# Stage boundaries taken tile by tile in a chain of graph and feed-forward layers

**Profiler page.** How to read it: one execution, slowest core, us unless ns; L and a number is a source line. 1 busy time by engine, 2 the same in 40 slices (tenths; PEclk the granted TensorE clock), 3 DMA queues, 4 the chain that set the end, 5 groups by cost and what they waited for, 6 DMA issues and landing times.

```text
span 1439.4 us, 21609 instructions
## 1 busy us (share of the span) xinstructions
PE 1337.9 (93%) x7960; PEld 1163.3 (81%) x7960; DVE 1003.5 (70%) x1663; ACT 624.8 (43%) x786; POOL 222.6 (15%) x160
## 2 busy tenths in 40 slices
PE   6799999987899999987888999999999999999986
PEld 4499999864689999976676789889888888988765
DVE  7888888858687888855855666556556656656554
ACT  2256655444356665543433443343343333333421
POOL 0033444421034344430000000000000000002000
PEclk9999999999999999999989999999999999999998
DMA  9465556543266556633323444544534544544600
GB/s 346 137 209 178 168 181 205 172 109 108 81 192 203 163 165 194 193 110 110 120 93 140 168 146 172 192 146 164 200 146 156 201 152 151 202 150 141 210 21 22
DMA packets 103718, 227.32 MB, mean 158 GB/s; under 512 B 16688, under 2 KB 34672, under 8 KB 103684
## 3 DMA queue, kind: packets, MB, share of 16 engines
q1 hardware_dynamic: 74940, 196.37, 38.9%
q10 hardware_dynamic: 18808, 27.85, 6.3%
q0 software_dynamic: 9936, 2.66, 2.0%
HBM read 216.56 MB, written 10.29 MB: 158 GB/s over the span
## 4 chain that ended last, share of the span: by engine, by line
PE 58%; DVE 25%; issue 9%; ACT 5%; DMA 2%; DVEq 1%; ACTq 0%; SPq 0%
PE bank L411 57%; DVE w_lo L1115 6%; DVE hid_lo L1115 2%; ACT w_hi L849 2%; DVE h_lo L1115 2%; DVE neg_b L1255 1%; DVE scores_b L1203 1%; DVE scores_b L1205 1%; DVE same L1226 1%; DMA w_in<-L_gnn_W 1%; ACT z_b L917 1%; DVE scores_b L1121 1%; DVE spare L1121 1%; ACT neg_b L849 1%; PE bank L502 1%
## 5 line engine op out<-in xcount | busy, mean ns | idle before, releaser
L1115 DVE TENSOR_TENSOR w_lo<-w_in,w_hi 128x2304 fp32r<-128x2304 f32 (+4 forms) x162 | 396.3, 2477 | 89.9 <-ACT w_hi L849 89.8
L849 ACT ACTIVATE w_hi<-w_in 128x2304 fp32r<-128x2304 f32 (+4 forms) x162 | 327.9, 2062 | 245.7 <-PE bank L411 204.4
L411 PE MATMUL bank<-w_hi,xT_hi 128*128 128x384 f32 (+3 forms) x942 | 323.8, 344 | 9.1 <-DVE xT_lo L1115 7.4
L411 PE MATMUL bank<-w_lo,xT_hi 128*128 128x384 f32 (+3 forms) x942 | 309.9, 341 | 0.0
L411 PE MATMUL bank<-w_hi,hid_hi 128*128 128x512 f32 (+2 forms) x858 | 295.3, 344 | 10.1 <-DVE hid_lo L1115 6.9
L411 PE MATMUL bank<-w_lo,hid_hi 128*128 128x512 f32 (+2 forms) x858 | 273.0, 339 | 0.0
L411 PE MATMUL bank<-w_hi,xT_lo 128*128 128x384 f32 (+3 forms) x942 | 247.5, 341 | 0.0
L411 PE MATMUL bank<-w_hi,hid_lo 128*128 128x512 f32 (+2 forms) x858 | 225.9, 340 | 0.0
L411 PEld LDWEIGHTS bank<-w_hi,xT_hi 128*128 128x128 f32 (+1 forms) x942 | 179.1, 190 | 36.1 <-issue 8.8
L411 PEld LDWEIGHTS bank<-w_hi,hid_hi 128*128 128x128 f32 (+1 forms) x858 | 163.3, 190 | 46.9 <-DVE hid_lo L1115 7.2
L411 PEld LDWEIGHTS bank<-w_lo,xT_hi 128*128 128x128 f32 (+1 forms) x942 | 179.0, 190 | 13.8
(11 more groups left out here) (226 smaller groups left out, 1551.0 us busy)
## 6 DMA issues: line engine op xcount, KB each, us to landing
w_in<-L_gnn_W_rel SPq DMA_DIRECT2D x68, 1152.0 KB, 5.7
w_in<-L_gnn_W SPq DMA_DIRECT2D x66, 1152.0 KB, 5.6
table<-zrow SPq DMA_DIRECT2D x1, 9216.0 KB, 36.6
scores_b<-table ACTq DMA_DIRECT2D x34, 256.0 KB, 3.0
a_bc<-L_gnn_a_src ACTq DMA_DIRECT2D x18, 384.0 KB, 3.6
a_bc<-L_gnn_a_dst ACTq DMA_DIRECT2D x18, 384.0 KB, 4.7
key_row<-key_rows SPq DMA_DIRECT2D x15, 256.0 KB, 3.3
w_in<-ffn_out SPq DMA_DIRECT2D x4, 864.0 KB, 6.4
```

What stands on the lines that cost most here:

```text
L411: return pe.matmul(out, lhsT, rhs, start=start, stop=stop, **kw)
L849: act.activation(out, ps, func, **kw).then_inc(mark, 1)
L1115: return dve.tensor_tensor(out, a, b, op)
```

**Old kernel.**

| what | before |
|---|---|
| median time | 1436.43 us |
| profiled execution's own time | 1441.33 us |
| its span | 1439.4 us |
| TensorE matmul busy | 1337.9 us (93%) |
| VectorE busy | 1003.5 us (70%) |
| ScalarE busy | 624.8 us (43%) |
| zero multiplications among the matmuls | 87.7 us, 372 of them, 386 ns each |
| chain that ended last | PE 58%, DVE 25%, issue 9%, ACT 5%, DMA 2% |

**Reference program.**

```
x = x + L0_gnn(_layernorm(x), ...)   # GAT, 8 heads, then a second GAT of one head
x = x + L0_ffn(_layernorm(x), ...)   # FFN0: 768 -> 96 -> 768, first six rows by gated atoms
x = x + L1_gnn(_layernorm(x), ...)   # GAT again, other weights
x = x + L1_ffn(_layernorm(x), ...)   # FFN1: 768 -> 512 -> 768 -> 768, normalised, gamma and beta
x = x + L2_gnn(_layernorm(x), ...)   # GCN: (x @ W), then a weighted sum over neighbours
x = x + L2_ffn(_layernorm(x), ...)   # FFN2: 8 experts, the best one only
x = x + L3_gnn(_layernorm(x), ...)   # 34 relations (mean over neighbours @ W_rel), then a GCN
x = x + L3_ffn(_layernorm(x), ...)   # FFN3: 8 experts, the best two

def gat_conv(x, src, dst, W, a_src, a_dst, b, heads, out_ch):
    h = (x @ W).reshape(n, heads, out_ch)
    e = leaky_relu(alpha_src[src] + alpha_dst[dst], 0.2)      # alpha_* = h . a_*
    alpha = softmax of e over the edges of each dst
    return segment_sum(h[src] * alpha, dst) + b               # elu follows, then the second GAT
```

**Patch.**

- At the boundaries, the tiles go through one after the other: tile 0 is scaled, transposed (into two banks of its own, three blocks each), rounded and multiplied; tile 1 is transposed behind the fourth of the six blocks of tile 0's products (`of_tile`). FFN0 and FFN1, whose products need both tiles at once, wait with `of_both`.
- The GCN's sums over neighbours run by source tile: both outputs take source tile 0 first, then source tile 1.
- In the last head of a GAT, the second weight is rounded where other heads round the next head's first weight, into the half that the last `up` left; its chain of exponentials and roundings goes third by third (`kept`, `negative`, `exponential`, `unit`, `rounded`, `remainder`), and `down_last` begins with the first third. The weight halves of the layers change places (`half_of`, `layer`, `1 - layer`).
- `plus_beta` of FFN1 stands earlier, and the rounding of FFN2's weight later than the GCN's tiles. FFN2's gating is done per tile, the routers move behind products.
- `load_key` is issued by ScalarE instead of SyncE. The numbers of zero multiplications change (11 to 4 + 2, 16 to 9 + 2, 22 + 21 to 3 + 2, 26 to 8, and others).

```diff
-            def transposed(i, b=4, n=(0, 0)):
-                for m in range(M):
-                    idle(b, n[m])
-                    pe.wait_ge(ln_xn, 2 * i + m + 1)
-                    for j in range(3):
...
+            def turn_tile(i, m, n=0):
+                idle(TURNED[i][m][0], n)
+                pe.wait_ge(ln_xn, 2 * i + m + 1)
+                for half in range(2):
+                    for k in range(3):
+                        last = pe.transpose(bank[TURNED[i][m][half]][:, k * P:(k + 1) * P],
+                                            xn[:, m, (3 * half + k) * P:(3 * half + k + 1) * P], ident[:, :])
+                    last.then_inc(ln_t, 1)
+
+            def of_tile(i, m):
+                def ready(k):
+                    if m == 0 and k % 3 == 0:
+                        pe.wait_ge(ln_low, 4 * i + k // 3 + 1)
+                    if m == 1 and k == 0:
+                        pe.wait_ge(ln_low, 4 * i + 4)
+                    if m == 0 and k == 4 and i > 0:
+                        turn_tile(i, 1)
+                return ready
...
                 def down_last(h, n):
-                    for _ in range(26):
+                    for _ in range(8):
                         mm(bank[1][:, :], zero[:, 0:P], zero[:, :], False, False, skip_group_check=True)
+                    weights(n)
                     for j in range(3):
                         pe.wait_ge(hid_low, (h + HEADS * layer) * 3 + j + 1)
-                    weights(n)
-                    for m, (b, c0_, c1, o) in SUMMED:
-                        for k in range(K):
...
+                        if j == 1:
+                            continue
+                        for m, (b, c0_, c1, o) in SUMMED:
+                            for k in ((0, 1) if j == 0 else (2, 3, 4, 5)):
...
-                idle(4, 8)
                 pe.wait_ge(e_cntT_low, 1)
-                pe.wait_ge(g_low, 2 * s + 2)
-                for m in range(M):
-                    nodes(m, NODE_BANKS, [part(cntT_hi, ...) for sm in range(M)], of_h).then_inc(g_out, 1)
+                for sm in range(M):
+                    idle(AGG_BANKS[1][0][0], 0 if sm else 2)
+                    pe.wait_ge(g_low, 2 * s + sm + 1)
+                    for m in range(M):
...
             # ScalarE, one head
-                    if not last_head:
-                        high(h * 2 + (n0 + 2), h * 2 + (c0 + 3), 0, parts=(0,))
+                    high(h * 2 + (n0 + 2), h * 2 + (c0 + 3), layer, parts=(0,))
                     attend(u, ahead)
...
-                    if last_head:
-                        high(n2, h * 2 + (c0 + 4), 1)
...
             # ScalarE, between FFN1 and the GCN
             high_chunk(C_GCN2)
-            deviation(0, 0, 1, 1)
-            high_chunk(C_FFN2)
-            transposed(4)
+            for m in range(M):
+                deviation(m, m)
+                evict_tile(4, m)
+            high_chunk(C_FFN2)
             # ScalarE, between FFN2 and the relations
             for m in range(M):
...
                     keep(outb[:, m, o:o + c1 - c0], bank[b][:, c0:c1], f_act[2])
-            deviation(0, 1)
-            transposed(6)
+                if m == 0:
+                    deviation(0)
+            evict_tile(6, 0)
+            deviation(1)
+            evict_tile(6, 1)
             # VectorE
-            def both(stream):
...
+            def boundary(i, stream, bias=None, after_first=lambda: None):
+                step(stream(0))
+                stats_of(0)
+                step(stream(1))
+                scaled(0)
+                stats_of(1)
+                low_tile(i, 0)
+                after_first()
+                scaled(1)
+                low_tile(i, 1)
+                if bias is not None:
+                    biased(bias)
...
             # VectorE, FFN1
+            dve.wait_ge(ld_mid, LD_MID[1])
+            plus_beta()
             low_chunk(C_FFN1 + 2)
...
             low_chunk(C_GCN2)
-            dve.wait_ge(ld_mid, LD_MID[1])
-            plus_beta()
             for m in range(M):
                 dve.wait_ge(*((f_mm[1], 4) if m == 0 else (w_used, used(C_FFN1 + 2))))
                 step(affine_out(m, True))
-                normalise(m)
+                stats_of(m)
+                scaled(m)
+                low_tile(4, m)
```

More of the change, by code:

```diff
@@ L442, in idle, with of_both, ready @@
                     mm(bank[b][:, :], zero[:, 0:P], zero[:, :])
-            def transposed(i, b=4, n=(0, 0)):
-                for m in range(M):
-                    idle(b, n[m])
-                    pe.wait_ge(ln_xn, 2 * i + m + 1)
-                    for j in range(3):
[L450 to L454, removed]
+            def turn_tile(i, m, n=0):
[15 more added lines that the diff above has]
+                return ready
+            def of_both(i):
+                def ready(k):
+                    if k % 3 == 0:
+                        pe.wait_ge(ln_low, 4 * i + 3 + k // 3)
+                return ready
             def pair(mark, before, k):
@@ L459, in pair, with nodes @@
                     pe.wait_ge(mark, before + k // 2 + 1)
-            def nodes(m, banks, lhs, rhs, mark=None, before=0):
+            def nodes(m, banks, lhs, rhs, ready=lambda k: None):
                 n = len(lhs)
                 for k in range(n):
-                    if mark is not None:
-                        pair(mark, before, k)
+                    ready(k)
                     last = mm3([(bank[b][:, c0:c1], rhs(k, o, o + c1 - c0)) for (b, c0, c1, o) in banks[m]],
                                lhs[k], k == 0, k == n - 1)
[L469 to L478, removed]
                 return last
@@ L523, in up @@
                                 pe.wait_ge(w_low[k // 3], n + 1)
-                            if m == 0 and first:
-                                pair(ln_low, 6 * layer, k)
-                            last = mm3([(bank[banks[j]][:, 0:HALF], part(w_hi, w_lo, slice(0, P), 0, k, slice(j * HALF, (j + 1) * HALF)))
+                            if first:
+                                of_tile(2 * layer, m)(k)
+                            last = mm3([(bank[banks[j]][:, 0:HALF], part(w_hi, w_lo, slice(0, P), layer, k, slice(j * HALF, (j + 1) * HALF)))
                                         for j in range(2)],
@@ L539, in down @@
                             pe.wait_ge(w_low[k // 3], n + 1)
-                        last = mm3([(bank[b][:, c0_:c1], of_w(1)(k, o, o + c1 - c0_)) for (b, c0_, c1, o) in SUM_BANKS[m]],
+                        last = mm3([(bank[b][:, c0_:c1], of_w(1 - layer)(k, o, o + c1 - c0_)) for (b, c0_, c1, o) in SUM_BANKS[m]],
                                    part(hid_hi, hid_lo, slice(0, P), k, slice(m * P, (m + 1) * P)), False,
@@ L658, in _, with columns @@
             nodes(0, NODE_BANKS, [hid0[0]] + [(ZT[0][:, d * P:(d + 1) * P], ZT[1][:, d * P:(d + 1) * P]) for d in range(ATOMS)],
-                  of_w(1, FH + 1)).then_inc(f_mm[0], 1)
+                  of_w(0, FH + 1)).then_inc(f_mm[0], 1)
             pe.wait_ge(e_cntT_low, 1)
-            nodes(1, NODE_BANKS, [hid0[1]], of_w(1, FH + 1)).then_inc(w_used, 1)
-            transposed(2, n=(16, 0))
+            nodes(1, NODE_BANKS, [hid0[1]], of_w(0, FH + 1)).then_inc(w_used, 1)
+            turn_tile(2, 0, 9)
+            idle(2, 2)
             gat(1)
-            transposed(3, n=(11, 0))
-            def columns(count, half, hi, lo, ks, first_bank, marks, mark, before):
+            turn_tile(3, 0, 4)
+            idle(2, 2)
+            turn_tile(3, 1)
+            def columns(count, half, hi, lo, ks, first_bank, marks, ready):
                 for c in range(count):
@@ L708, in router @@
                 last.then_inc(f_mm[s], 1)
-            transposed(4, n=(22, 21))
-            gcn(0, 1, C_GCN2)
-            transposed(5, n=(12, 0))
-            router(2)
[L717 to L723, removed]
+            gcn(0, 1, C_GCN2, 4, 3)
@@ new lines, in _, with gated @@
+            turn_tile(5, 0, 8)
+            idle(6, 2)
+            def gated(m, half, ready):
+                for k in range(K):
+                    ready(k)
+                    last = mm3([(bank[((3, 5), (4, 7))[m][half]][:, :], of_w(half)(k, 0, INNER))],
+                               part(xT_hi, xT_lo, slice(0, P), k, slice(m * P, (m + 1) * P)), k == 0, k == K - 1)
+                return last
+            chunk(C_FFN2)
+            gated(0, 0, of_tile(5, 0))
+            gated(1, 0, of_tile(5, 1)).then_inc(w_used, 1)
@@ L724, in _ @@
+            router(2)
+            chunk(C_FFN2 + 1)
+            gated(0, 1, lambda k: None).then_inc(f_mm[2], 1)
+            gated(1, 1, lambda k: None).then_inc(w_used, 1)
             pe.wait_ge(x_many, 1)
             mm(bank[1][:, 0:2], ones[:, :], many[:, 0:2]).then_inc(x_type, 1)
[L726 to L730, removed]
+            for m in range(M):
+                idle(2, 4 if m else 0)
+                pe.wait_ge(f_dve[2], 2 + m)
+                for j in range(2):
```

(192 more changed lines are left out.)

159 lines of the change are left out of this document (82 added, 77 removed).

**Forecast.** Between unchanged loops over heads and relations, TensorE was taken to wait for a serial VectorE and ScalarE chain. Savings of 12, 9, 8, 5 and 4 us sum to 38, 34 kept: 1402 us, between 1392 and 1417.

**Outcome.** The kernel now needs 1.4% less time.

The changed kernel takes 1418.84 us in the median of four executions (1413.81 to 1420.46); the kernel before, beside it, takes 1437.06 us (1436.06 to 1438.47). That is 18.2 us less, a ratio of 0.9862 with a 95% interval of 0.9836 to 0.9888. Run twice more, each time with the kernel before on the same chip, the changed kernel took 1418.09 against 1443.32 us (0.9830, 0.9810 to 0.9851) and 1415.44 against 1440.59 us (0.9820, 0.9788 to 0.9852), 25.2 us less both times. The kernel before spreads most: 1435.5 us at a mean granted clock of 0.985 to 1445.7 us at 0.978. The two profiled executions are 27.4 us apart.

The account below looks back on a forecast made before the run.

Parts of the forecast that it names:

- the last heads of the two GAT layers: Last head of each GAT: second weight rounded earlier leaves the chain, products start by thirds; 6 us a layer, 12 in all.
- the term of 9 us: Ordinary boundaries between stages: tile 0 goes first, one transposition moves under products; about 2 us each at five, 9 with start.
- less at FFN0: Boundary into FFN0: gain under about 2 us, since VectorE must wait for tile 1 behind the atoms' products.
- its last 4 us: Sums by source tile, gating by tile and the last GCN together give 4 us.
- FFN1 to the GCN: Beta addition leaves the productless stretch, tile 0 is multiplied while tile 1 goes through its two normalisations: 8 us.
- 19.7 us from 698.58: From FFN1 to the GCN, 698.58 to 718.24: 19.7 us said to pass without a product.
- the addition of beta: Between FFN1 and the GCN: its 1.83 us leave the stretch without products, part of that stage's 8 us.
- From FFN2 to the relations: Stretch from 785.48 to 794.22: tile 0's normalisation moves ahead, giving 5 us.
- The allowance of 4 us: Whole kernel: 34 of 38 us kept, for transfers and weight roundings ending some waits and TensorE's lower clock with less filler.
- the forecast sum of 38: Whole kernel: all predicted savings together, 38 us, of which 34 were kept.

**Why the prediction fell short.**

Forecast were 1402 us, between 1392 and 1417, and 34 us less. The direction was right, and the measured median of 1418.84 us lies 1.8 us above the range; the saving was 18.2 us there and 25.2 us in each of two further comparisons, of which one ended above the range (1418.09) and one inside it (1415.44).

- **The main cause of the gain was forecast: the last heads of the two GAT layers.** Put alone into the kernel before, with the key load and the halves that belong to them, they bring 17.0 us (1426.30 against 1443.32); everything else without them brings 8.8 (1431.82 against 1440.59). The forecast was 6 us a layer, 12 in all; the traces show about 9 for the first layer and 7 for the second. The weight's 5.03 us on VectorE left the chain. In the first layer the transfer of FFN0's weight left it too, which the forecast left out. Before, SyncE issued it behind a key load that waited for VectorE's comparison of keys (`same`); the chain before shows both:

```profile
304.20 0.80 DVE same L1226 x4
...
305.92 10.14 DMA w_in<-ffn_in
```

  With the last heads put back as they were, a transfer of 9.95 us stands in the chain again. No run parts the key load, moved to ScalarE, from the last heads. It cost the loop over heads nothing that the traces show: from the second GAT's first product to its last head's `attend` 241.2 us passed before and 241.6 after.

- **The step that failed is the term of 9 us for "about 2 us each, at five such boundaries, less at FFN0", with the start.** All that is not the last heads was forecast at 26 us and brought 8.8, and these boundaries are the largest part of what is missing. From the first addition of the output to the next first product, the two profiled executions do show about 2 us each at three of them: 2.3 into the second GAT, 2.4 into FFN2, 2.0 into FFN3; the start gave 0.9. But FFN0 took 4.5 us more (3.4 in a second execution of the changed kernel) and the boundary into FFN1 0.6 more (6.2 to 6.8 us), which leaves about 2.5 of the 9 us. FFN1's products need both tiles at once, so handling the tiles in turn cannot start them earlier; it spends two rounds of transposition, rounding and subtraction one after the other. With the last heads alone FFN1 began at 655.15 us, with the whole change at 657.12 and 656.07 in two executions. At FFN0, the forecast did see that VectorE waits for tile 1 behind the atoms' products, and took it for a smaller gain. It was a loss, since behind that wait stood nearly the whole chain of the gates: in the changed kernel VectorE stands idle for 4.4 us until tile 1 is transposed and rounded, subtracts tile 1's remainder until 339.08 us, and the gates' dots follow, behind a short reduction, at 339.67, though they read nothing of tile 1. The Trainium skill ("DVE: scalar operands, raw-bit mode, write accounting and state across instructions", section 5) says that "the DVE's queue is one in-order queue", and the trace agrees.

- **The same mechanism took the gain at the last GCN**, which the forecast had among its last 4 us. ScalarE stood at tile 1's rounding, so the next weight was rounded later, its buffer came free later and the following transfer landed later: 28.3 us became 29.7. With tile 1 transposed ahead of the products there and in FFN0, this stage took 25.3 us in place of 30.0, FFN0 31.3 in place of 33.3, and the kernel 1413.12 in place of 1418.09 us. FFN0 stays above its 29.9 us of before even so.

- **FFN1 to the GCN was sized right**: 8 us were forecast, 9.1 measured between the traces (63.5 to 54.5). Two of its readings were not. The forecast counted 19.7 us from 698.58 as free of products; FFN1's last products run into them until 703.34, where zero multiplications begin:

```profile
702.98 0.51 PE L411 MATMUL bank<-w_hi,xT_lo 128*128 128x512 f32 x2
703.34 4.92 PE L411 MATMUL bank<-zero 128*128 128x512 bf16 x22
```

  And the addition of beta did not leave the chain. It stands there at 668.31 us after the change (1.75 us), now in front of a weight's remainder, which starts 13.0 us behind FFN1's first product where it was 12.5. The first addition of FFN1's output (`z_b`) starts 28.5 us behind FFN1's first product, where it was 30.2; the other 7.4 us are gained behind it, where tile 0 is multiplied while tile 1 is normalised.

- From FFN2 to the relations 5 us were forecast and 2.7 kept. The first products of the relations' stage start 31.3 us earlier than before, but their unbroken run of 3264 products only 28.4. Before, 15.75 of the 18.4 us between the two were products. Now the chain goes through other work of VectorE and ScalarE there (remainders, additions, a weight's rounding) and takes 21.3 us.

- **The allowance of 4 us for transfers and a lower clock covers what the runs show of the clock.** With 64 more zero multiplications in front of waits the mean granted clock rose from between 0.978 and 0.981 to between 0.986 and 0.989, and the time fell from 1415.44 to 1412.20 us, by 3.2. Whether the changed kernel loses anything to the clock against the kernel before is not shown: on the same chips that had 0.977 to 0.985. The Trainium skill ("TensorE: Matmul & The Clock Gate", "Part 1: The HAM clock gate") says that "the default state is throttled, and activity releases the throttle"; the trace agrees, with a granted clock of 0.82 over the 28 us around the last GCN's end and 0.94 there once the wait was filled.

- What stays open: the two profiled executions are 27.4 us apart, so that the forecast sum of 38 came short by about 11; the first comparison of medians shows 9 us less than 27.4. The executions of the kernel before differ by up to 10 us with their mean clock, and those in the first comparison were among its fastest. Why their clock differs from execution to execution no run here shows.

**What to carry to other kernels.**

Before you move one tile's work ahead of the other's, write down what each in-order engine has queued behind the tile that now comes later: weight roundings that free a buffer, and chains that need only the first tile. If such work stands behind a wait for products, transpose the second tile ahead of the products, which won 5.0 us here, or, untried in these runs, put that work in front of the wait. A stage whose first product needs both tiles gained nothing here from handling them in turn. The larger gain lay elsewhere: work that has no need of the late data (here a weight's rounding) taken out of the serial tail.

**What the runs showed of the hardware that was not expected.**

- The granted clock is no constant of a kernel: the kernel before ran from 1435.5 us at 0.985 to 1445.7 us at 0.978 on two chips, and from 1435.5 to 1443.9 us on one of them. In slices of 4 us the clock falls to 0.50, 1.2 of 2.4 GHz. Between two executions of the changed kernel many of these places stay: 0.50 and 0.58 between 736 and 740 us, 0.50 in both between 1352 and 1356. Some move: between 332 and 336 us the clock was 0.60 in the one and 1.00 in the other.
- Shorter waits did not by themselves raise the clock. The mean over the changed kernel (0.977 to 0.981) is under that with the last heads alone (0.984 to 0.990), which kept the thicker filling of the boundaries, although the changed kernel is the faster one, 1418.09 against 1426.30 us.
